# Last expert's rows: gathered sums, added in the eviction and scattered to the output

## The chip, the core and the metric

The kernel runs on one core of a Trainium2 chip. The metric is the device time of one execution in microseconds. The engines are named as in the profile: PE is TensorE, DVE is VectorE, ACT is ScalarE, POOL is GpSimd, SP is SyncE, which here only issues DMAs. One profiled execution shows what each engine did and when; its times count from the start of its span.

## What is computed

There are 1250 rows of 1024 values. A graph layer is followed by a layer of eight experts, of which each row uses two. Both are added to their input.

```python
edge_index = jnp.stack([src, dst])
x = x + _L0_gnn_ref(_layernorm(x, axis=-1), edge_weight, L0_gnn_bias, edge_index)
# experts, on hs = _layernorm(x):
router_logits = jnp.einsum('bth,eh->bte', hs, router_w)
topk_values, topk_indices = jax.lax.top_k(router_logits, 2)
topk_weights = jax.nn.softmax(topk_values, axis=-1)
h1 = jax.nn.gelu(jnp.einsum('bth,efh->btef', hs, w1) + b1, approximate=False)
expert_outputs = jnp.einsum('btef,ehf->bteh', h1, w2) + b2
mixed_output = sum over the two chosen experts of expert_output * topk_weight
x = x + mixed_output
```

The last two lines are shortened into words. The output is the 1250 rows of x.

## The kernel before

The first half of the span (to about 285 us) computes the graph layer and the router in ten tiles of 128 rows, here called token tiles. Each token tile's result, x after the graph layer, goes to the DRAM array `acc`, its normalised rows to the DRAM array `rows`, and one entry per chosen expert (row to gather, row to add to, weight) to the DRAM array `lists`, sorted by expert.

The second half works on expert tiles of up to 128 entries. With these inputs the experts get 315, 282, 300, 320, 320, 301, 330 and 332 rows, so each has three tiles and there are 24, numbered 0 to 23: tiles 18 to 20 are those of expert 6, tiles 21 to 23 those of expert 7, the last. `last` is 23. All engines run a loop over the tiles, each in its own written order, and wait for each other with semaphores:

- POOL: `gather(i+3)` copies the gather indices of a tile from its entries and gathers its 128 rows from `rows` into `xs` (in `arena`) with an indirect DMA. `add_rows(i)` waits until the add of tile i-1 has landed (`y_added`), copies the destinations to `dest_i`, waits for `y_done`, and adds the tile `yout` to `acc` with an indirect DMA (line 506). `gather(24)` and `gather(25)` gather rows of no use, which the uniform loop still waits for.
- PE: `layer1(i+1)`, `turn_rows(i+2)` (8 transposes, needs the gather of tile i+2), `layer2(i)` (24 matmuls into `psA`), `turn_h(i+1)`. After the loop comes `layer2(23)`.
- DVE: `sum_h(i+1)`, `split_h(i+1)`, `copy_rows(i+2)`, `sum_y(i)` (line 1086: `psA`/64 plus bias into `ysum`, the tile `xln`), `copy_h(i+1)`, which `layer2(i+1)` needs. In the first tile of an expert it also splits the next expert's weights.
- ACT: `gelu(i+1)`, `high_rows(i+2)`, the loads of entries, and `gated(i)` (line 656: `ysum` times the row's weight into `yout`; needs `ysum_done` and the landing of the add of tile i-1).
- SP: after all weight loads it copies the ten token tiles of `acc` to `out` (lines 389 to 398), DRAM to DRAM. Each copy waits until all adds are in that can still change its rows; `needed` holds that number of adds for each copy, from the count of expert 7's rows up to that token tile.

Of the kernel before, what the change touches and what calls it, by code (L numbers as in the profile page):

```python
# [21 lines left out]
ALU = mybir.AluOpType  # L22
# [8 lines left out]
P = 128  # L31
N = 1250
# [30 lines left out]
TILES_MAX = (2 * N + E * (P - 1)) // P  # L63
# [35 lines left out]
def build_program(nc, x, src, dst, edge_w, bias, router, w1u, w2u, b1, b2, c16, c32, ci, cl, out):  # L99
    ctx = ExitStack()  # L100
    with ctx:
# [49 lines left out]
        wsum = xln2[:]  # L151
# [60 lines left out]
        dest_i = sb("dest_i", [P, 1], I32)  # L212

# [14 lines left out]
        for name in """k32_in consts_in edges_in biases_in ffn_bias_in pads_set codes_set quant_done edges_turned  # L228
# [9 lines left out]
                       ysum_done y_done dest_done y_added out_done  # L238
# [53 lines left out]
        def _(sp):  # L292
# [19 lines left out]
            sp.dma_start(lists, cl).then_inc(S["lists_set"], 16)  # L312

# [81 lines left out]
            sp.wait_ge(S["y_added"], 16 * sp.value_load(needed[0:1, TILES - 1:TILES],  # L395
                                                        min_val=E - 1, max_val=TILES_MAX))
# [5 lines left out]
        def _(pool):  # L402
# [68 lines left out]
            pool.wait_ge(S["lists_set"], 16)  # L471
# [44 lines left out]
        def _(act):  # L516
# [154 lines left out]
            with act.Fori(0, last) as i:  # L671
# [12 lines left out]
                gated(i)  # L684
            gated(last)
# [5 lines left out]
        def _(dve):  # L691
# [247 lines left out]
            def rank_slots(t, h):  # L939
# [5 lines left out]
                c_rk.inc(dve.tensor_copy(before[0:1, t:t + 1], psK[0:1, E - 1:E]))  # L945
# [95 lines left out]
            T_(dve.tensor_scalar(cnts[:, 2, :], cnti[:], 1.0, None, ALU.max))  # L1041
            T_(dve.tensor_tensor_scan(cnts[:, 4, :], cnts[:, 3, :], cnts[:, 2, :], 0.0, ALU.mult, ALU.add))
            c_tab.inc(dve.tensor_scalar(before[:, TILES:TILES + 1], counts[:, E - 1:E], 1.0, None, ALU.max))
# [18 lines left out]
            dve.tensor_scalar(needed[:], needed[:], cnts[:, 4, E - 2:E - 1], None, ALU.add).then_inc(S["needed_done"], 1)  # L1062
# [49 lines left out]
            with dve.Fori(0, last) as i:  # L1112
# [6 lines left out]
                sum_y(i, e0)  # L1119
                copy_h(i + 1)  # L1120
                next_weights(e0, first_tile, range(RING + 2, UNITS))
            sum_y(last, E - 1)
# [262 lines left out]
```

## Time and profile before

| | us |
|---|---|
| median of 3 runs | 626.66 (624.83 to 627.53) |
| the profiled execution | 626.51 |
| its span | 624.7 |

The profiled execution takes 1.8 us more than its span. Busy shares of the span: PE 75%, DVE 56%, ACT 40%, POOL 31%. The mean granted clock of PE is 0.93 of full speed; its two levels are 1.2 and 2.4 GHz. These shares mix stages; the change is in the last 70 us. There PE is the busy engine until 600 us, and no engine computes after 605.3 us: the last 19 us are an indirect add to `acc` and copies from `acc` to `out`.

How the views are read: the chain of waits lists, in order of time, the work that ended last, each piece followed back to what released it. A timeline lists each instruction with its start, its duration and, in brackets, how long its engine stood idle before it and what ended that. The DMA view gives, for the DMAs issued in a stretch, their size and the time from issue to landing.

### The profile page before, as it was taken

Reading aid. Unit: us, or ns where it says so; the run is one execution under the profiler, and the core shown is the slowest. Engines: PE = TensorE matmul, PEld = TensorE weight load, DVE = VectorE, ACT = ScalarE, POOL = GpSimd, SP = SyncE. Lnnn points to the kernel's source line nnn. Section 1 sums busy time; section 2 is a strip of 40 time slices with the busy share of each in tenths; the row PEclk is TensorE's granted clock in tenths of the full one; section 3 lists DMA queues with packets and bytes.
Section 4 is the critical chain, followed back from the end, with each engine's and each line's share of the span. In section 5 each row is a group of like instructions: output and inputs, shape, how many; then the busy total and the mean of one; then the engine's idle time right before and its main releaser. Section 6 shows DMA issues by size and latency. Waiting matters only on the chain.

```text
span 624.7 us, 11196 instructions
## 1 busy us (share of the span) xinstructions
PE 466.3 (75%) x2629; PEld 246.4 (39%) x2630; DVE 351.6 (56%) x679; ACT 247.3 (40%) x386; POOL 191.2 (31%) x407
## 2 busy tenths in 40 slices
PE   1015276595998888940689999999999999999930
PEld 0013144342544445420345545445454445555410
DVE  4983377504777776654166664837566483753410
ACT  0399733212343333230163553636255363633210
POOL 5674000022444555542012232222232223233220
PEclk9999699898999999975689999999999999999985
DMA  4200043285788888530567596867959687535576
GB/s 148 34 1 2 19 116 79 70 257 163 229 229 220 212 216 228 162 135 11 193 200 238 134 302 170 274 185 212 301 132 303 155 249 210 106 90 95 140 168 194
DMA packets 41180, 102.80 MB, mean 165 GB/s; under 512 B 8988, under 2 KB 17934, under 8 KB 40974
## 3 DMA queue, kind: packets, MB, share of 16 engines
q1 hardware_dynamic: 27694, 69.84, 34.7%
q0 software_dynamic: 9280, 31.50, 23.1%
q10 hardware_dynamic: 4176, 1.11, 0.9%
q8 instruction: 13, 0.21, 0.1%
q14 instruction: 17, 0.14, 0.1%
HBM read 75.12 MB, written 28.42 MB: 166 GB/s over the span
## 4 chain that ended last, share of the span: by engine, by line
PE 38%; DMA 15%; issue 11%; DVE 11%; POOL 10%; ACT 9%; SPq 2%; POOLq 1%; ACTq 1%; DVEq 0%
PE psW L1286 15%; PE psA L1309 13%; DMA arena<-rows,gidx 11%; ACT arena L544 6%; PE psT L1144 4%; PE psW L1161 3%; DVE bn L701 3%; POOL nwt L427 2%; DMA xin<-x 2%; SPq L344 2%; POOL nwt L426 1%; PE psA L1161 1%; ACT xTs L529 1%; DVE arena L1001 1%; DVE xTs L898 1%
## 5 line engine op out<-in xcount | busy, mean ns | idle before, releaser
L1286 PE MATMUL psW<-arena,xTs 128*128 (+1 forms) x576 | 132.3, 387 | 3.7 <-DVE xTs L1069 3.6
L1309 PE MATMUL psA<-arena,xTs 128*128 (+1 forms) x576 | 128.2, 379 | 1.7 <-DVE xTs L1096 1.7
L1286 PEld LDWEIGHTS psW<-arena,xTs 128*128 128x128 f16 x576 | 56.4, 100 | 69.6 <-issue 7.0
L1309 PEld LDWEIGHTS psA<-arena,xTs 128*128 128x128 f16 x576 | 56.3, 98 | 64.4 <-DVE xTs L1096 1.9
L1232 PE MATMUL psA<-arena,xTs 128*128 128x512 f16 x240 | 58.8, 402 | 16.0 <-DVE xTs L898 12.0
L506 POOL DMA_INDIRECT acc<-xb,dest_i x24 | 42.1, 1753 | 79.3 <-ACT xb L656 78.4
L1109 DVE SCALAR_TENSOR_TENSOR arena<-staging,arena 128x1024 f32 x56 | 65.4, 1219 | 1.7 <-issue 1.2
L665 ACT ACTIVATE arena<-staging 128x1024 f32 (+1 forms) x56 | 54.5, 1047 | 22.1 <-DMA ents<-lists 22.1
L656 ACT ACTIVATE xb<-xln,ents 128x1024 f32<-128x1024 f32 x24 | 27.5, 1145 | 89.1 <-DMA ents<-lists 48.0
L1232 PE MATMUL psW<-arena,xTs 128*128 128x512 f16 x240 | 54.4, 379 | 4.6 <-DVE xTs L898 4.6
L1161 PE MATMUL psW<-arena,xTs 128*128 x176 | 28.1, 316 | 37.8 <-issue 22.4
L1086 DVE SCALAR_TENSOR_TENSOR xln<-psA,arena 128x1024 f32<-128x1024 f32 x24 | 29.3, 1222 | 39.9 <-PE psA L1309 39.9
L1078 DVE SCALAR_TENSOR_TENSOR xin<-psW,arena 128x512 f32<-128x512 f32 x24 | 16.5, 689 | 49.4 <-PE psW L1286 47.7
L1232 PEld LDWEIGHTS psA<-arena,xTs 128*128 128x128 f16 x240 | 23.9, 102 | 45.7 <-DVE xTs L898 14.0
L544 ACT ACTIVATE arena<-arena,whi 128x128 f16<-128x128 f16 (+1 forms) x140 | 41.1, 385 | 0.0
L1144 PE MATMUL psT<-k,arena 128*128 128x128 f32 x200 | 27.4, 281 | 18.3 <-DMA arena<-rows,gidx 18.3
L1069 DVE TENSOR_TENSOR xTs<-psT,xTs 128x1024 f16<-128x1024 f32 x25 | 30.6, 1225 | 16.1 <-ACT xTs L650 15.9
L501 POOL COPY dest_i<-ents 128x1 int32 x24 | 6.7, 277 | 104.2 <-DMA acc<-xb,dest_i 104.2
L642 ACT ACTIVATE xb<-xin 128x512 f32<-128x512 f32 x24 | 15.1, 630 | 58.1 <-DVE xin L1078 58.1
L1161 PEld LDWEIGHTS psW<-arena,xTs 128*128 128x128 f16 x176 | 19.1, 109 | 46.9 <-issue 40.4
L583 ACT ACTIVATE staging<-arena,ab 128x1024 f32<-128x1024 f32 x10 | 12.4, 1240 | 58.7 <-POOL ab L433 58.7
L447 POOL DMA_INDIRECT lists<-ent,slot_i x20 | 20.2, 1011 | 49.0 <-DVE slot_i L950 45.9
(167 smaller groups left out, 623.0 us busy)
## 6 DMA issues: line engine op xcount, KB each, us to landing
staging<-w1u SPq DMA_DIRECT2D x32, 512.0 KB, 5.2
staging<-w2u SPq DMA_DIRECT2D x32, 512.0 KB, 5.8
xb<-bias SPq DMA_DIRECT2D x10, 512.0 KB, 6.0
xb<-x POOLq DMA_DIRECT2D x10, 512.0 KB, 5.6
acc<-arena SPq DMA_DIRECT2D x10, 512.0 KB, 3.8
rows<-staging SPq DMA_DIRECT2D x10, 512.0 KB, 5.5
out<-acc SPq DMA_DIRECT2D x9, 512.0 KB, 5.1
arena<-staging SPq DMA_DIRECT2D x64, 64.0 KB, 2.4
```

Of the source, the lines that this page charges most:

```text
L506: pool.indirect_dma_start(acc, bass.IndirectOffsetOnAxis(ap=dest_i[:, 0:1], axis=0), yout, None, compute_op=ALU.add).then_inc(S["y_added"] ...
L544: ins = act.activation(hot4[:, k, :], hot4[:, k, :], ACT.Copy, scale=w4[:, k:k + 1])
L656: act.activation(yout, ysum, ACT.Copy, scale=ents[:, bass.ds(i & 7, 1), 2:3].rearrange("p a n -> p (a n)").bitcast(F32)).then_inc(S["y_don ...
L665: act.activation(to, staging[:, u, :], ACT.Copy, scale=SCALE).then_inc(S["hi_done"], 1)
L1069: dve.tensor_tensor(xsT[:, 1], psT[:], xsT[:, 0], ALU.subtract).then_inc(S["xsT_copied"], 1)
L1086: dve.scalar_tensor_tensor(ysum, psA[:].rearrange("p a n -> p (a n)"), 1.0 / SCALE, bias2, ALU.mult, ALU.add).then_inc(S["ysum_done"], 1)
L1109: dve.scalar_tensor_tensor(base[:, 1, :], staging[:, u, :], SCALE, base[:, 0, :], ALU.mult, ALU.subtract).then_inc(S["lo_done"], 1)
L1144: ins = pe.transpose(psT[:, k, :], row_tile[:, k * P:(k + 1) * P], ident32)
L1161: ins = pe.matmul(to, code1h[:, r, k, c, :], hot4[:, :, c, :], start=(start and k % 2 == 0 and c == 0), stop=False, skip_group_check=True)
L1232: ins = pe.matmul(psG[h][:, b * HALF:(b + 1) * HALF].rearrange("p (s n) -> p s n", n=P), xT[:, h, part, k, :], wT[:, k, b * SHI // 2:(b + ...
L1286: ins = pe.matmul(psH, xsT[:, part, k, :], slot[:, wpart, k // 2, cols], start=(k == 0 and part == 0 and wpart == 0), stop=(k == KB - 1 an ...
L1309: ins = pe.matmul(psA[:, b, :], hT[:, part, f, :], slot[:, wpart, 4 + f, b * HALF:(b + 1) * HALF], start=(f == 0 and part == 0 and wpart = ...
```

## The change

Expert 7's tiles no longer add to `acc`. In place of that:

- The copies from `acc` to `out` wait for expert 6's rows only: `needed` counts tiles 0 to 17 plus the tiles of expert 6 up to a token tile's rows. The first four copies wait for 19 adds, the next three for 20, the last three for 21 (before: three for 22, four for 23, three for 24).
- Before it computes on a tile of expert 7, POOL gathers the tile's rows of `acc` into `sofar` (`take_sofar`, an indirect DMA), computes `base` = bias times weight plus `sofar` in two passes over 128x1024 values (`base_of`), and DVE's eviction computes `psA` times weight/64 plus `base` straight into `yout` (`finish_y`). ACT's `gated` is left out for these tiles.
- POOL scatters `yout` to `out` (`put_rows`), once all ten copies have landed, and ignores destinations beyond row 1249.
- Expert 7 has at least two tiles in the tables (two more small DVE instructions). SP copies 128 rows of x behind `acc` at the start, since padding entries of the last expert now read there. ACT's and DVE's loops are split into one over tiles 0 to 20 and one from 21 on; POOL's loop over tiles 0 to 20 raises four more semaphores.

```diff
-                tiles_needed = sp.value_load(needed[0:1, bass.ds(t, 1)], min_val=E - 1, max_val=TILES_MAX)
+                tiles_needed = sp.value_load(needed[0:1, bass.ds(t, 1)], min_val=E - 2, max_val=TILES_MAX)
...
+            def take_sofar(i):
+                pool.tensor_copy(dest_i[:], ents[:, bass.ds(i & 7, 1), 1:2].rearrange("p a n -> p (a n)")
+                                 ).then_inc(S["dest_done"], 1)
+                pool.wait_ge(S["dest_done"], i + 1)
+                pool.sem_inc(S["pool_passed"], 1)
+                pool.indirect_dma_start(sofar, None, acc, bass.IndirectOffsetOnAxis(ap=dest_i[:, 0:1], axis=0)
+                                        ).then_inc(S["sofar_in"], 16)
+
+            def base_of(i, nth):
...
+                pool.tensor_scalar(gate64[:], gate, 1.0 / SCALE, None, ALU.mult)
+                pool.tensor_scalar(base, ffn_bias[:, (E - 1) % 4, F:F + D], gate, None, ALU.mult
+                                   ).then_inc(S["gated_b"], 1)
+                pool.wait_ge(S["gated_b"], i + 1)
+                pool.wait_ge(S["sofar_in"], 16 * nth + 16)
+                pool.sem_inc(S["pool_passed"], 1)
+                pool.tensor_tensor(base, base, sofar, ALU.add).then_inc(S["base_done"], 1)
...
+            def put_rows(i):
+                pool.wait_ge(S["y_added"], 16 * i)
...
+                pool.wait_ge(S["ysum_done"], i + 1)
+                pool.sem_inc(S["pool_passed"], 1)
+                pool.indirect_dma_start(out, bass.IndirectOffsetOnAxis(ap=dest_o[:, 0:1], axis=0), yout, None,
+                                        bounds_check=N - 1, oob_is_err=False).then_inc(S["y_added"], 16)
...
-            with pool.Fori(0, last) as i:
+            with pool.Fori(0, rest) as i:
                 gather(i + 3)
                 add_rows(i)
...
-            add_rows(last)
+            pool.wait_ge(S["ffn_bias_in"], 32 * E)
+            pool.wait_ge(S["y_added"], 16 * rest)
+            take_sofar(rest)
+            with pool.Fori(0, more) as nth:
+                i = rest + nth
+                base_of(i, nth)
+                take_sofar(i + 1)
+                gather(i + 3)
+                pool.wait_ge(S["out_done"], 16 * TILES)
+                put_rows(i)
+            base_of(last, more)
+            pool.wait_ge(S["out_done"], 16 * TILES)
+            put_rows(last)
+            pool.wait_ge(S["y_added"], 16 * last + 16)
...
+            def finish_y(i, e):
+                dve.wait_ge(S["l2_done"], i + 1)
+                dve.wait_ge(S["base_done"], i + 1)
+                dve.wait_ge(S["y_added"], 16 * i)
+                dve.sem_inc(S["dve_passed"], 1)
+                dve.scalar_tensor_tensor(yout, psA[:].rearrange("p a n -> p (a n)"), gate64[:, 0:1], base,
+                                         ALU.mult, ALU.add).then_inc(S["ysum_done"], 1)
```

`rest` is 21 and `more` is 2 here.

The first place is POOL's loop over the tiles, as it is run for tiles 21 and 22. Before, the gather of three tiles ahead stands first (`gidx`, then `rows` into `arena`), then the add of this tile:

```order
L481 COPY gidx<-ents 128x1
L485 DMA arena<-rows,gidx 128x1024 [waits gidx_done]
L500 REGISTER_ALU
L501 REGISTER_ALU [waits y_added]
L501 ISA
L501 COPY dest_i<-ents 128x1
L503 REGISTER_ALU
L506 DMA acc<-xb,dest_i 1378x1024 [waits dest_done,y_done]
L509 REGISTER_ALU
L509 COMPARE_AND_BRANCH
```

After, for the same tiles, the loop starts with the passes of `base_of` (here from the copy of the weight) and the start of `take_sofar(i+1)`; `xin` is `base`, `xln2` is `sofar`:

```order
L532 COPY gate_c<-ents 128x1
L534 REGISTER_ALU
L537 TENSOR_SCALAR gate64<-gate_c 128x1 [waits gate_copied]
L538 TENSOR_SCALAR xin<-arena,gate_c 128x1024
L541 ISA [waits gated_b]
L543 TENSOR_TENSOR xin<-xin,xln2 128x1024 [waits sofar_in]
L523 REGISTER_ALU [waits base_done]
L523 ISA
L523 COPY dest_i<-ents 128x1
```

and goes on with the gather of `sofar`, then the gather of three tiles ahead, then the scatter to `out`:

```order
L527 DMA xln2<-acc,dest_i 128x1024 [waits dest_done]
L486 ISA
L488 REGISTER_ALU [waits ents_in]
L489 REGISTER_ALU [waits xs_done]
L490 REGISTER_ALU [waits xs_in]
L490 ISA
L490 COPY gidx<-ents 128x1
L494 DMA arena<-rows,gidx 128x1024 [waits gidx_done]
L549 REGISTER_ALU [waits out_done]
L550 ISA [waits y_added]
L550 COPY dest_o<-ents 128x1
L555 DMA out<-xb,dest_o 1250x1024 [waits dest_o_done,ysum_done]
```

So the gather of three tiles ahead, first in the loop before, stands behind the two passes, their wait for `sofar_in`, and another indirect DMA.

The second place is DVE's eviction of `psA` and the instruction behind it in the loop, `copy_h`, which the next `layer2` waits for. Before:

```order
L1086 REGISTER_ALU [waits y_done,l2_done]
L1086 REGISTER_ALU
L1086 ISA
L1086 SCALAR_TENSOR_TENSOR xln<-psA,arena 128x1024
L1096 COPY xTs<-psW 128x2x512 [waits ht_done]
```

After, in the loop that starts at tile 21:

```order
L1168 REGISTER_ALU [waits base_done,l2_done]
L1170 SCALAR_TENSOR_TENSOR xb<-psA,gate64,xin 128x1024 [waits y_added]
L1180 COPY xTs<-psW 128x2x512 [waits ht_done]
L1189 COMPARE_AND_BRANCH
L1191 REGISTER_ALU
```

The eviction no longer waits for ACT (`y_done`) but for POOL's `base_done` and for the landing of the DMA before (`y_added`), and the copy stays behind it.

## Rows read from the trace of the kernel before

**Rows 1.** Chain that ended last, 500 to 625: start, us, engine, tile, line.
```profile
587.24 5.19 PE psA L1309 x24
...
592.73 1.24 DVE xln L1086
...
594.25 1.16 ACT xb L656
...
596.22 7.75 DMA acc<-xb,dest_i
...
604.16 1.16 ACT xb L656
...
605.92 1.82 POOLq L101
```

**Rows 2.** SP's timeline, 590 to 625: start, us, queue, line, operation, count.
```profile
591.04 4.38 SPq L393 DMA_DIRECT2D out<-acc  x3
...
616.64 0.55 SPq L393 DMA_DIRECT2D out<-acc  x1
...
619.93 0.54 SPq L397 DMA_DIRECT2D out<-acc  x1
```

**Rows 3.** DMA view, 616 to 625: KB each, us from issue to landing.
```profile
out<-acc SPq DMA_DIRECT2D x1, 392.0 KB, 4.4
```

**Rows 4.** POOL's timeline, 572 to 580.
```profile
572.86 1.60 POOL L506 DMA_INDIRECT acc<-xb,dest_i  x1 [4.95 <-ACT xb L656]
...
576.86 0.99 POOL L485 DMA_INDIRECT arena<-rows,gidx  x1 [0.81 <-POOL gidx L481]
579.22 0.18 POOL L501 COPY dest_i<-ents 128x1 int32 x1 [1.37 <-DMA acc<-xb,dest_i]
```

**Rows 5.** PE's, then DVE's timeline, 580 to 602.
```profile
586.20 1.04 PE L1144 MATMUL psT<-k,arena 128*128 128x128 f32 x8
...
594.61 5.35 PE L1309 MATMUL psA<-arena,xTs 128*128 128x512 f16 x24 [1.74 <-DVE xTs L1096]
...
582.19 0.68 DVE L1096 COPY xTs<-psW 128x1024 f16<-128x1024 f16 x1
...
600.00 1.23 DVE L1086 SCALAR_TENSOR_TENSOR xln<-psA,arena 128x1024 f32<-128x1024 f32 x1 [5.45 <-PE psA L1309]
```

**Rows 6.** DMA view near 572.9, 596.2 and 606.1: adds, us to landing.
```profile
acc<-xb,dest_i POOLq DMA_INDIRECT x1, 6.1
...
acc<-xb,dest_i POOLq DMA_INDIRECT x1, 7.7
...
acc<-xb,dest_i POOLq DMA_INDIRECT x1, 10.3
```

**Rows 7.** DMA view near 565.2 and 506.8: gathers, us to landing.
```profile
arena<-rows,gidx POOLq DMA_INDIRECT x1, 4.7
...
arena<-rows,gidx POOLq DMA_INDIRECT x1, 9.0
```

**Rows 8.** POOL's timeline, 0 to 9.
```profile
0.71 0.31 POOL L403 MEMSET xln<- 128x256 int32 x1 [0.29 <-POOLq L1378]
...
1.21 6.95 POOL L405 IOTA staging<- 128x8192 int16 x1
```

**Rows 9.** Chain that ended last, 280 to 334.
```profile
290.78 2.00 DMA ents<-lists
...
298.44 1.98 PE psT L1144 x8
...
302.77 7.97 PE psW L1286 x24
...
315.43 6.76 PE psW L1286 x24
```

**Rows 10.** Windows of 1 us: busy us, PEclk (granted), DMA share, GB/s.
```profile
605.00:606.00 1.00, 0.00 (x0) 0.00 (x0) 0.00 (x0) 0.31 (x1) 0.00 (x0) 0.52 1.22 393
```

**Rows 11.** DVE's timeline, 286 to 291.
```profile
286.56 0.16 DVE L1041 TENSOR_SCALAR cnts<-cnti 1x8 f32<-1x8 int32 x1
...
289.92 0.18 DVE L1058 SCALAR_TENSOR_TENSOR ftab<-tf 1x31 int32<-1x31 f32 x1
```

More of the change, by code:

```diff
@@ L150, in build_program @@
         xln2 = sb("xln2", [P, D], F32)
-        wsum = xln2[:]
+        sofar = xln2[:]
+        base = xin[:, 0, :]
         xTs = sb("xTs", [P, 3, 2, KB, P], F16)
@@ L510, in _ @@
+            with pool.Fori(0, rest) as i:
                 gather(i + 3)
                 add_rows(i)
-            add_rows(last)
+                pool.sem_inc(S["gate_copied"], 1)
+                pool.sem_inc(S["gated_b"], 1)
+                pool.sem_inc(S["base_done"], 1)
+                pool.sem_inc(S["dest_o_done"], 1)
+            pool.wait_ge(S["ffn_bias_in"], 32 * E)
[8 more added lines that the diff above has]
+                put_rows(i)
@@ L670, in _, with tile_of @@
             split_high_units(0, range(RING))
-            with act.Fori(0, last) as i:
+            def tile_of(i, gate):
                 e, _, first_tile = experts_of(act, i)
@@ L683, in _ @@
                     split_high_units(e_next, range(RING))
-                gated(i)
-            gated(last)
+                if gate:
+                    gated(i)
+            rest = act.value_load(last_tile[0:1, E - 2:E - 1], min_val=E - 2, max_val=TILES_MAX - 2) + 1
+            with act.Fori(0, rest) as i:
+                tile_of(i, True)
+            with act.Fori(rest, last) as i:
+                tile_of(i, False)
             act.wait_ge(S["ents_in"], 16 * (last + 4))
@@ L1041, in _ @@
             T_(dve.tensor_scalar(cnts[:, 2, :], cnti[:], 1.0, None, ALU.max))
+            T_(dve.tensor_scalar(cnts[:, 2, E - 1:E], cnts[:, 2, E - 1:E], 2.0, None, ALU.max))
+            c_tab.inc(dve.tensor_scalar(last_more[:], cnts[:, 2, E - 1:E], -1.0, None, ALU.add))
             T_(dve.tensor_tensor_scan(cnts[:, 4, :], cnts[:, 3, :], cnts[:, 2, :], 0.0, ALU.mult, ALU.add))
-            c_tab.inc(dve.tensor_scalar(before[:, TILES:TILES + 1], counts[:, E - 1:E], 1.0, None, ALU.max))
+            c_tab.inc(dve.tensor_scalar(before[:, TILES:TILES + 1], counts[:, E - 2:E - 1], 1.0, None, ALU.max))
             c_tab.inc(dve.tensor_scalar(last_tile[:], cnts[:, 4, :], -1.0, None, ALU.add))
@@ L1110, in next_weights, with tile_of @@
                                                  ALU.mult, ALU.subtract).then_inc(S["lo_done"], 1)
-            with dve.Fori(0, last) as i:
+            def tile_of(i, evict):
                 e0, e1, first_tile = experts_of(dve, i)
@@ L1118, in _ @@
                 next_weights(e0, first_tile, range(RING, RING + 2))
-                sum_y(i, e0)
+                evict(i, e0)
                 copy_h(i + 1)
                 next_weights(e0, first_tile, range(RING + 2, UNITS))
-            sum_y(last, E - 1)
+            rest = dve.value_load(last_tile[0:1, E - 2:E - 1], min_val=E - 2, max_val=TILES_MAX - 2) + 1
+            with dve.Fori(0, rest) as i:
+                tile_of(i, sum_y)
+            with dve.Fori(rest, last) as i:
+                tile_of(i, finish_y)
+            finish_y(last, E - 1)
         @block.tensor
```

29 lines of the change are left out of this document (23 added, 6 removed).

## The prediction

> **What bounds the kernel now.** The views were read in this order: the chain of waits, to see what ends last; the timelines of the last 70 us, to see what each engine waits for there; the DMA view, for landings. In the chain the reader is to see where PE stops ruling [rows 1]: the matmuls of tile 22 from 587.24, an eviction on DVE, the gating on ACT, then the add of tile 22, 7.75 us from issue to landing, then ACT's gating of tile 23 at 604.16, released by that landing, and the last add at 605.92. From there only DMAs are left. SP issues three copies from 591.04 on, some 1.9 us apart, and the last three only from 616.64 to 619.93 [rows 2], when the add of tile 23 has landed. The last copy takes 4.4 us to land [rows 3], so all is in at 624.3, and the span ends 0.4 us later. The last matmul of the kernel is over at 600.0; DVE's last eviction runs from 600.00 to 601.23 [rows 5]. So the tail behind the last eviction is 624.7 - 601.2 = 23.5 us. That is what the change attacks.
>
> **What goes.** ACT's gating of tiles 21 to 23, the adds of these tiles and all copies behind tile 23. What stands behind the last eviction afterwards is one scatter. POOL's indirect DMA starts 0.8 us after its release (ACT ends at 595.4, the DMA starts at 596.22 [rows 1]); the wait behind a landing is the 0.4 us from above. The landing of a plain scatter of 4 KB rows is not in this trace. Its nearest rows are the gather at 4.7 us [rows 7] and the add at 6.1 us [rows 6]; it lies near the gather, since it too moves each row once, and I take 4.7, with 6.1 as the upper end and the plain copy's 4.4 [rows 3] as the lower. The new tail is 0.8 + 4.7 + 0.4 = 5.9 us in place of 23.5: 17.6 us less. The question is how late the last eviction gets.
>
> **Copies under expert 6's tiles.** The ten copies move to the adds of tiles 18, 19 and 20. They meet these adds and the gathers. An add lands after 6.1 us alone, 7.7 with three copies before it and 10.3 in the thick of four [rows 6]. For the add of tile 20, issued at 572.86 and landed at 579.1 before [rows 4], I take the middle of 6.1 and 10.3, 8.2: landed at 581.1, with the range 579 to 583.2. A gather for tile 23, issued at about 565.2, may take 9.0 instead of 4.7 [rows 7] and then lands at 574.2, shortly ahead of its transposes at about 574.5 (11.7 us before those of tile 24 [rows 5]). So PE is covered until its `layer1(23)` ends at 586.2; if a gather took over 9.3 us there, the excess would fall into the idle time found next.
>
> **The first tile of expert 7.** POOL waits for the landing at 581.1. A copy and the start of an indirect DMA take 0.18 + 0.81 us and its issue 0.99 [rows 4], 2.0 together. The gather of `sofar` so starts at 582.1, beside the last three copies. Between 4.7 and 9.0 [rows 7] I take the middle, 6.9: landed at 589.0. The bias pass runs before that and is hidden. The sum pass is not. No POOL pass over 1024 values is in the trace. A pass that only writes costs 6.95 us for 8192 elements, 0.85 ns each, and a 256-element fill takes 0.31 us [rows 8]. One stream of 1024 is thus 0.9 + 0.1 = 1.0 us, which bounds both passes from below. With each operand its own stream the sum pass has three, 2.8 us, and the bias pass two, 1.9 us: the upper bounds. I take 2.0 for the sum pass (two reads, writing hidden) and 1.1 for the bias pass (one). `base_done` then is at 589.0 + 0.3 + 2.0 = 591.3.
>
> The Trainium skill (GPSIMD Engine Reference, section 3, Performance versus the Vector engine) says to use VectorE for elementwise work and gives 4497 ns for a GpSimd `tensor_tensor` of 2048 values. No row here shows such a pass; by that figure 1024 values would be 2.2 us, an estimate that makes the sum below 0.2 us longer: the second time that the pass counts, it stays within the slack.
>
> **What now is late.** DVE evicts tile 21 at 591.3 instead of 581.05, and `copy_h(22)` behind it, at 582.19 before [rows 5], follows. But a later step decides. In POOL's order `gather(24)` stands behind the passes and behind `take_sofar(22)`. Before it was issued at 576.86 [rows 4]. Now: 591.3 + 2.0 for `take_sofar(22)`, + 1.0 to its own start, = 594.3, and + 4.7 = 599.0. PE's `turn_rows(24)`, at 586.20 before [rows 5], has to wait for it, although the rows are of no use, and `layer2(22)` stands behind. PE is idle for some 12.6 us. In the trace, with no matmul since 599.96, the granted clock is 0.52 in the microsecond from 605 [rows 10], the lower level. At the lower level, at the start of the expert stage, the eight transposes took 2.0 us, and the 24 matmuls 8.0 and 6.8 [rows 9], in place of 0.9 and 5.2 [rows 1, 5]. So 2.0 for the transposes and 7.4, the middle, for the matmuls: `layer2(22)` ends at 599.0 + 2.0 + 7.4 = 608.4, 16 us later than before.
>
> **To the end.** The eviction of tile 22 starts 0.3 us later and takes 1.2: 609.9. The copy and the matmuls of tile 23 start 1.9 us after the start of the eviction (592.73 and 594.61 [rows 1, 5]), at 610.6, and take 5.35 [rows 5]: 616.0. On POOL the scatter of tile 22 starts at 609.9 + 0.8 = 610.7, is issued by 611.7 and lands at 615.4. `base_of(23)` follows the issue: two short instructions of 0.2, 1.1, 2.0 and some 0.5 between them, 4.0 in all: 615.7. These three things are within 0.6 us of each other. The last eviction runs from 616.3 to 617.5. With the new tail of 5.9 the span is 623.4: the last eviction comes 16.3 us later, the tail is 17.6 us shorter. The profiled execution lies 1.8 us above its span, which gives **625.2 us** against 626.51, and that one lies 0.15 below the median. So the forecast is 0.2% below before.
>
> **Edits at nothing.** The two added DVE instructions cost up to 0.2 us each, in a chain that ends at 290.10 [rows 11]; the loads of entries wait for the router's lists until 290.78 [rows 9], which covers them. If that cover were gone, they would cost 0.3 us. The copy of x rows is issued on SP at about 6.8 us and delays one bias load by 0.6 us, which is wanted much later. The four semaphore instructions of POOL in each loop and the second copy of the loops fall into idle time of POOL (1.37 us before its copy at 579.22 [rows 4]) and of DVE and ACT.
>
> **Rivals.**
> 1. *The gathers and adds do not feel the copies.* For it: the copies are issued 1.9 us apart, so the queues have gaps. Against: 10.3 us for the last add. The add of tile 20 lands at 579.1 (-2.0) and `sofar` after 4.7 (-2.2): 621.0 us, faster by 0.9%.
> 2. *The clock doesn't fall in PE's gap.* -1.1 for the transposes and -2.2 for the matmuls: 621.9. Against: rows 10.
> 3. *POOL is the bound.* Its passes cost their upper bounds and the scatter costs what the add does, issue 1.6 instead of 1.0 [rows 4] and landing 6.1. Sum pass of tile 21: +0.8. Then `base_of(23)`: +0.6 for the issue, +0.8 and +0.8, less 0.3 of slack, +1.9. Last landing: +1.4. Together +4.1: 629.3 us, slower by 0.4%. It decides once `base_of` takes over 4.3 us.
> 4. *The indirect DMAs are slowed to the seen ends*, in expert 7's first tile: the add +2.1, `sofar` +2.1, `gather(24)` up to 9.0, +4.3: 633.7, slower by 1.1%. It decides when the three together lose over 1.3 us to the sum above, where the gain is gone.
>
> **How the numbers follow.** Chances: the forecast 0.43, rival 1 0.20, rival 2 0.07, rival 3 0.18, rival 4 0.12. What a measurement of this kernel can tell from no change is about 0.5%, 3.1 us: 623.5 to 629.8. Faster by more: rivals 1 and 2 and a little of the forecast's lower side, 0.30. Slower by more: rival 4, half of rival 3 and a little of the forecast's upper side, 0.26. Between: 0.44. The range 620.5 to 631.5 takes in rivals 1 to 3 and leaves out most of rival 4.
>
> **What would show it.** In the profile after: four copies from about 558, three from 568 to 571 and three from about 581; `take_sofar` starting at 582; a gap of PE of 12 to 13 us ahead of the eight transposes near 599, with a granted clock of 0.5 behind it; the last eviction near 616 and one scatter behind it; the chain going through POOL's sum pass and `gather(24)`. The forecast is wrong if PE's gap is under 9 us or over 16, if POOL's passes over 1024 values take under 1 us or over 3, if the scatter lands in under 4 us or over 6, or if anything ahead of 557 us moves by over a microsecond.

## The result and the profile after

| | before | after |
|---|---|---|
| median of 4 executions, us | 625.92 | 634.34 |
| runs, us | 624.83 to 627.53 | 633.85 to 636.47 |
| profiled execution / its span, us | 626.51 / 624.7 | 633.85 / 632.0 |
| end of the last eviction, us | 601.2 | 620.6 |
| from there to the end of the span, us | 23.5 | 11.4 |

The changed kernel takes 1.0139 of the time before (in brackets, here and below, the 95% interval) [1.0104, 1.0174]: 1.4% longer, where the prediction said 0.2% shorter, and outside its range of 620.5 to 631.5. The last eviction comes 19.4 us later (forecast 16.3), and the tail behind it is 12.1 us shorter (forecast 17.6): +7.3 us of span.

**The middle came out near the forecast**, in part since misses offset each other. This is the chain that ended last, after the change, from the landing of tile 20's add to `layer2(22)` (start, us, what); it answers to [rows 1].

```profile
571.49 8.62 DMA acc<-xb,dest_i
...
581.37 8.29 DMA xln<-acc,dest_i
...
589.84 2.35 POOL xin L543
...
595.55 5.05 DMA arena<-rows,gidx
...
600.65 1.97 PE psT L1235 x8
602.62 6.35 PE psA L1400 x24
```

The add lands after 8.6 us (forecast 8.2), `sofar` after 8.3 (6.9). Then the sum pass on POOL, and behind it on POOL's queue `take_sofar(22)` and at last `gather(24)`, whose rows nobody uses. It starts at 595.55 (forecast 594.3). PE's timeline (columns as in [rows 5]) shows the gap of 15.7 us that it leaves; before, the transposes followed at 586.20 without a gap.

```profile
579.63 5.34 PE L1377 MATMUL psW<-arena,xTs 128*128 x24
600.65 1.97 PE L1235 MATMUL psT<-k,arena 128*128 128x128 f32 x8 [15.68 <-DMA arena<-rows,gidx]
602.42 6.55 PE L1400 MATMUL psA<-arena,xTs 128*128 x24
608.80 0.61 PE L1387 MATMUL psW<-k,xb 128*128 128x128 f16 x8
611.16 5.35 PE L1400 MATMUL psA<-arena,xTs 128*128 128x512 f16 x24 [1.76 <-DVE xTs L1180]
```

The granted clock in this gap, by windows of 2 us (busy us of PE, instructions, PEclk, DMA share, GB/s):

```profile
586.00:588.00 2.00, 0.00 (x0) 0.94 0.89 324
588.00:590.00 2.00, 0.00 (x0) 0.50 0.26 108
...
602.00:604.00 2.00, 2.00 (x7) 0.50 0.00 0
604.00:606.00 2.00, 2.00 (x9) 0.79 0.04 1
606.00:608.00 2.00, 2.00 (x11) 1.00 0.00 0
```

PE had ended `layer1(23)` at 585.0. From 588 on the clock is at 0.50, its lower level (1.2 of 2.4 GHz), and it is back at 1.00 at 606: the transposes take 1.97 us (forecast 2.0), the matmuls 6.55 (7.4). `layer2(22)` ends at 609.0, 0.6 us behind the forecast.

**The end did not.** POOL's timeline from the scatter of tile 22 to that of tile 23:

```profile
611.41 1.01 POOL L555 DMA_INDIRECT out<-xb,dest_o  x1 [1.42 <-DVE xb L1170]
612.42 0.20 POOL L532 COPY gate_c<-ents 128x1 int32 x1
612.82 0.22 POOL L537 TENSOR_SCALAR gate<-gate_c 128x1 f32<-128x1 f32 x1 [0.20 <-POOL gate_c L532]
613.12 2.86 POOL L538 TENSOR_SCALAR xin<-arena,gate_c 128x1024 f32<-128x1024 f32 x1
616.25 2.34 POOL L543 TENSOR_TENSOR xin<-xin,xln 128x1024 f32<-128x1024 f32 x1 [0.27 <-POOL xin L538]
618.93 0.18 POOL L550 COPY dest_o<-ents 128x1 int32 x1 [0.34 <-POOL xin L543]
621.48 1.05 POOL L555 DMA_INDIRECT out<-xb,dest_o  x1 [2.37 <-DVE xb L1170]
```

And DVE's, the last two evictions:

```profile
609.23 1.28 DVE L1170 SCALAR_TENSOR_TENSOR xb<-psA,gate,xin 128x1024 f32<-128x1024 f32 x1 [4.30 <-PE psA L1400]
...
619.30 1.28 DVE L1170 SCALAR_TENSOR_TENSOR xb<-psA,gate,xin 128x1024 f32<-128x1024 f32 x1 [8.19 <-POOL xin L543]
```

`base_of(23)` takes 6.2 us from 612.42 to 618.60 (forecast 4.0), so the last eviction waits for POOL and not for PE, whose matmuls were over at 616.5. Then the scatter starts at 621.48 and lands. The DMA view near 621.5 (us from issue to landing) has the scatter:

```profile
out<-xb,dest_o POOLq DMA_INDIRECT x1, 3.3
```

And the view of line 102, the end of the block, has the DRAIN that closes POOL's queue (three durations in ns, first and last start in us):

```profile
L102 POOLq DRAIN  x1: 6855/6855/6855, 624.9 to 624.9; - x1
```

The scatter has landed at 624.8, after 3.3 us, 1.4 less than forecast. But 6.86 us of a DRAIN on POOL's queue follow it, and the span ends at 632.0. Before, POOL had such a DRAIN too (line 101 there); the last add in POOL's timeline stands under it:

```profile
L101 POOLq DRAIN  x1: 13817/13817/13817, 605.9 to 605.9; - x1
```

```profile
606.14 1.59 POOL L506 DMA_INDIRECT acc<-xb,dest_i  x1 [1.77 <-ACT xb L656]
```

It ended at 619.7, while SP's copies still ran, and didn't set the end. The last line of [rows 1], `605.92 1.82 POOLq L101`, is the start of this DRAIN; the prediction read it as the last add, which starts at 606.14. The sum of the differences to the forecast's span of 623.4 is 0.6 (up to `layer2(22)`), 2.5 (2.2 of them in `base_of(23)`) and 5.5 (the tail, 11.4 instead of 5.9) = 8.6 us, which is the 632.0.

One thing makes spans hard to compare: the start of `layer1(23)` lies between 579.5 and 583.0 us in executions whose code ahead of it is the same. So each kernel is given with its time from there to the end of the span, called *to the end*: 43.7 us before (624.7 - 581.02) and 52.4 after (632.0 - 579.63). That is +8.7; the part ahead moved by -1.4. Each such value is of one execution, and landings differ between executions too: the add of tile 20 took 8.6 us here and 9.9 in `no_last_scatter`, whose code is the same up to there. So differences of 1 to 3 us in this measure are weak by themselves, and the ratio of the times to those of the kernel before, over all executions, stands beside it.

### The profile page after: what moved, and what is told of

Read it like the earlier page. It is cut to its first block, busy times and chain, and to the rows that moved or that the text cites. A ratio compares the mean times of both kernels' runs of the same rounds, so it can differ in the third digit from the quotient of the medians.

```text
span 632.0 us, 11338 instructions
## 1 busy us (share of the span) xinstructions
PE 468.8 (74%) x2629; PEld 247.4 (39%) x2630; DVE 351.9 (56%) x681; ACT 244.0 (39%) x383; POOL 209.4 (33%) x425
## 4 chain that ended last, share of the span: by engine, by line
PE 30%; DMA 17%; issue 13%; DVE 12%; POOL 11%; ACT 11%; SPq 2%; ACTq 1%; POOLq 1%; DVEq 0%
PE psA L1400 12%; DMA arena<-rows,gidx 11%; PE psW L1377 9%; ACT arena L610 5%; PE psW L1252 3%; PE psT L1235 3%; DVE bn L774 3%; POOL nwt L436 2%; DMA xin<-x 2%; POOL nwt L435 2%; PE psA L1252 1%; ACT xTs L595 1%; DMA acc<-xb,dest_i 1%; DVE arena L1074 1%; DVE xTs L971 1%
## 5 line engine op out<-in xcount | busy, mean ns | idle before, releaser
L515 POOL DMA_INDIRECT acc<-xb,dest_i x21 | 37.2, 1772 | 65.5 <-ACT xb L722 65.5
L722 ACT ACTIVATE xb<-xln,ents 128x1024 f32<-128x1024 f32 x21 | 24.0, 1145 | 70.4 <-DMA ents<-lists 36.4
L1161 DVE SCALAR_TENSOR_TENSOR xln<-psA,arena 128x1024 f32<-128x1024 f32 x21 | 25.7, 1222 | 31.1 <-PE psA L1400 31.1
L1323 PEld LDWEIGHTS psA<-arena,xTs 128*128 128x128 f16 x240 | 23.9, 102 | 44.5 <-DVE xTs L971 12.6
L1235 PEld LDWEIGHTS psT<-k,arena 128*128 128x128 f32 x200 | 24.0, 148 | 40.8 <-DMA arena<-rows,gidx 38.1
L510 POOL COPY dest_i<-ents 128x1 int32 x21 | 4.3, 205 | 97.9 <-DMA acc<-xb,dest_i 97.9
L431 POOL TENSOR_SCALAR nwt<-mv 128x2 f32<-128x2 f32 (+1 forms) x12 | 2.7, 226 | 102.5 <-DVEq L790 102.3
```

Of the source, the lines that this page charges most:

```text
L515: pool.indirect_dma_start(acc, bass.IndirectOffsetOnAxis(ap=dest_i[:, 0:1], axis=0), yout, None, compute_op=ALU.add).then_inc(S["y_added"] ...
L722: act.activation(yout, ysum, ACT.Copy, scale=ents[:, bass.ds(i & 7, 1), 2:3].rearrange("p a n -> p (a n)").bitcast(F32)).then_inc(S["y_don ...
L1161: dve.scalar_tensor_tensor(ysum, psA[:].rearrange("p a n -> p (a n)"), 1.0 / SCALE, bias2, ALU.mult, ALU.add).then_inc(S["ysum_done"], 1)
L1235: ins = pe.transpose(psT[:, k, :], row_tile[:, k * P:(k + 1) * P], ident32)
L1323: ins = pe.matmul(psG[h][:, b * HALF:(b + 1) * HALF].rearrange("p (s n) -> p s n", n=P), xT[:, h, part, k, :], wT[:, k, b * SHI // 2:(b + ...
```

## Experiments on the end: the DRAIN and POOL's passes

All are edits of the changed kernel, but where said otherwise. The first asks whether the DRAIN is a fixed time or belongs to the last scatter.

```diff
-            pool.wait_ge(S["out_done"], 16 * TILES)
-            put_rows(last)
-            pool.wait_ge(S["y_added"], 16 * last + 16)
+            pool.wait_ge(S["ysum_done"], last + 1)
```

> The changed kernel without the scatter of tile 23: the rows of the last tile are not written, POOL only waits for DVE's last eviction (over at 620.6 in the changed kernel's trace). Three theories of what happened in the 11.4 us between that eviction and the end of the span (632.0). (a) POOL's DRAIN at the end of the program is tied to its last indirect DMA, about 10 us from its issue: the one left then is that of tile 22, issued at 611.4, so DRAIN is over by about 622 and the span ends at 621 to 622. (b) DRAIN costs POOL some 6.9 us at the end whatever came before: span about 627.5. (c) The scatter itself is slow (its data land late): span 621 too, but then DRAIN in this trace is short and in the changed kernel the landing takes up the time.

Measured 630.1 us, 1.0078 [1.0050, 1.0105]; to the end 48.9. POOL's timeline has its last indirect DMA:

```profile
612.02 1.01 POOL L555 DMA_INDIRECT out<-xb,dest_o  x1 [2.06 <-DVE xb L1168]
```

The view of line 102 has the DRAIN:

```profile
L102 POOLq DRAIN  x1: 6773/6773/6773, 621.4 to 621.4; - x1
```

Beginning 8.4 us after the issue of POOL's last DMA has ended, the DRAIN still takes 6.8 us. It isn't the tail of the last scatter: theory (b) holds, theories (a) and (c) fall. If it is a fixed time behind POOL's last instruction, POOL should come to it before the landing. So the second lets SP wait for the landing:

```diff
+            sp_last = sp.value_load(last_tile[0:1, E - 1:E], min_val=E - 1, max_val=TILES_MAX - 1)
+            sp.wait_ge(S["y_added"], 16 * sp_last + 16)
+            sp.sem_inc(S["sp_passed"], 1)
...
-            pool.wait_ge(S["y_added"], 16 * last + 16)
```

> The changed kernel with the wait for the last landing on SP instead of POOL, so that POOL's DRAIN starts right behind the issue of the last scatter (622.5) and not at its landing (624.8). If DRAIN's end is tied to the indirect DMA's issue, nothing changes: span 632.0. If DRAIN takes a fixed 6.9 us from its own start, the span ends at 629.5, 2.3 us earlier.

Measured 631.66 us, 1.0109 [1.0066, 1.0152]; to the end 49.5, 2.9 less, of which 2.4 lie behind the last eviction (9.0 us in place of 11.4), where 2.3 were expected. The intervals of the two ratios overlap, so the gain in time isn't clear of the noise; the place of the DRAIN is. POOL's timeline, its last DMA:

```profile
621.07 1.05 POOL L558 DMA_INDIRECT out<-xb,dest_o  x1 [2.37 <-DVE xb L1172]
```

And the view of line 102:

```profile
L102 POOLq DRAIN  x1: 8143/8143/8143, 620.8 to 620.8; - x1
```

The record opens while the scatter is still being issued (until 622.1) and closes at 628.9: 6.8 us behind the issue, beside the landing. The third is an edit of the kernel before: the last three copies are left out, so the rows from 896 on aren't written, and POOL waits for the landing of its last add, as after the change.

```diff
-            with sp.Fori(0, TILES - 1) as t:
+            with sp.Fori(0, TILES - 3) as t:
...
-            start = P * (TILES - 1)
-            sp.wait_ge(S["y_added"], 16 * sp.value_load(needed[0:1, TILES - 1:TILES],
-                                                        min_val=E - 1, max_val=TILES_MAX))
-            sp.dma_start(out[start:N, :], acc[start:N, :]).then_inc(S["out_done"], 16)
-            sp.wait_ge(S["out_done"], 16 * TILES)
+            sp.wait_ge(S["out_done"], 16 * (TILES - 3))
...
+            pool.wait_ge(S["y_added"], 16 * last + 16)
```

> The kernel before without its last three copies from acc to out (the rows from 896 on are not written), and with POOL waiting for the landing of the last add. The last add lands at about 616.4. If POOL's DRAIN takes 6.85 us from the moment POOL has nothing left, as in the changed kernel and in the one without its last scatter, it now stands in the open: span about 623.5, nearly what the kernel before takes, so that its last three copies cost almost nothing because they run beside this DRAIN. Rival: the DRAIN of the kernel before ended 12 us behind the issue of the last add (619.7) and would do so here: span 620.

Measured 624.57 us, 0.9983 [0.9967, 0.9999]; to the end 41.4, only 2.3 less than with all ten copies. The view of the block's end:

```profile
L101 POOLq DRAIN  x1: 6604/6604/6604, 614.1 to 614.1; - x1
```

So where POOL waits for the landing of its last add, its DRAIN stands in the open behind that landing in the kernel before too, and leaving out the three copies wins 2.3 us and not the 7.9 from the last add's landing (616.4) to theirs (624.3). Of the 2.3, 1.1 come from the last add, which lands after 9.2 us in place of 10.3. This run makes two edits at once: without the wait, POOL's DRAIN might have ended sooner, so it doesn't price the copies alone. It shows the core of the error: the tail that the change attacks held 23.5 us, but some 7 of them come back as soon as POOL is the engine that ends last.

Next, why the bias pass takes 2.86 us. It is costed with a constant in place of the per-partition weight (so expert 7's bias is weighted with 0.5):

```diff
-                pool.tensor_scalar(base, ffn_bias[:, (E - 1) % 4, F:F + D], gate, None, ALU.mult
+                pool.tensor_scalar(base, ffn_bias[:, (E - 1) % 4, F:F + D], 0.5, None, ALU.mult
```

> The changed kernel with the bias pass on POOL times a constant 0.5 instead of the row's weight (the rows of expert 7 come out with another bias), so that the pass reads one tensor and no scalar per partition. It took 2.87 us, more than the pass with two tensors, 2.34. If the scalar per partition is the cost, the pass falls to 1.1 to 1.4 us and the last eviction comes 1.5 us earlier; if a tensor_scalar pass is slow on POOL as such, it stays at 2.8 to 2.9 and nothing moves.

Measured 634.97 us, 1.0143 [1.0113, 1.0173]. POOL's timeline, the passes of tile 22:

```profile
602.60 2.78 POOL L538 TENSOR_SCALAR xin<-arena 128x1024 f32<-128x1024 f32 x1
605.65 2.34 POOL L543 TENSOR_TENSOR xin<-xin,xln 128x1024 f32<-128x1024 f32 x1 [0.27 <-POOL xin L538]
```

The operand is worth 0.1 us. A pass of POOL over 1024 fp32 values with a scalar takes 2.8 us, and one with two tensors 2.34. The second lies near the estimate of 2.2 us worked out from a figure of the Trainium skill (GPSIMD Engine Reference, section 3, Performance versus the Vector engine). Section 4.1, Engine selection, of the same page of the Trainium skill calls passes with one input on GpSimd roughly line-rate, next to two-input ones at half of VectorE's speed; here the pass with one tensor is the slower one on POOL, and the measurement decides.

## Experiments on the middle: what sets the gap

**The order on POOL.** `gather(i + 3)` goes first in POOL's loop over expert 7's tiles:

```diff
             with pool.Fori(0, more) as nth:
                 i = rest + nth
+                gather(i + 3)
                 base_of(i, nth)
                 take_sofar(i + 1)
-                gather(i + 3)
```

> The changed kernel with the gather of three tiles ahead moved to the front of POOL's loop for expert 7's tiles, ahead of the passes and of the gather of the sums. Theory that PE's gap comes from where this gather stands: transposes of tile 24 at about 585 instead of 600.65, layer2 of tile 22 at about 594.6 (behind DVE's eviction of tile 21) instead of 602.4, last eviction some 5 us earlier (POOL's passes then bound it), span about 627. Rival, that POOL's chain of passes alone sets the end: layer2 moves, but the last eviction moves by less than 2 us, span 630 or more.

Measured 631.89 us, 1.0088 [1.0059, 1.0117]; to the end 49.6, 2.8 less where 5 were expected (by the ratios 3.2). PE's timeline:

```profile
595.21 1.97 PE L1235 MATMUL psT<-k,arena 128*128 128x128 f32 x8 [6.84 <-DMA arena<-rows,gidx]
597.98 7.03 PE L1400 MATMUL psA<-arena,xTs 128*128 x24 [0.79 <-DVE xTs L1180]
604.84 0.61 PE L1387 MATMUL psW<-k,xb 128*128 128x128 f16 x8
610.73 7.47 PE L1400 MATMUL psA<-arena,xTs 128*128 128x512 f16 x24 [5.27 <-DVE xTs L1180]
```

The gap falls from 15.7 to 6.8 us, so the useless gather did gate the loop. But the next eviction waits for POOL's passes instead, until 608.78; PE gets a second gap, and its clock falls again (7.47 us for the last matmuls). Most of the win is lost to this wait.

**POOL's passes.** Both become one `scalar_tensor_tensor` on DVE:

```diff
-                base_of(i, nth)
+                pool.wait_ge(S["base_done"], i + 1)
...
+                dve.wait_ge(S["sofar_in"], 16 * nth + 16)
+                dve.sem_inc(S["dve_passed"], 1)
+                dve.scalar_tensor_tensor(base, ffn_bias[:, (E - 1) % 4, F:F + D], gate_c[:, 0:1].bitcast(F32), sofar,
+                                         ALU.mult, ALU.add).then_inc(S["base_done"], 1)
```

> The changed kernel with both passes over 128x1024 taken off POOL: DVE makes base in one scalar_tensor_tensor ahead of each eviction; order of POOL's DMAs as changed. Theory that POOL's passes (2.87 and 2.34 us, 6.2 with what lies between) are on the chain twice: gather for tile 24 some 1 us earlier, and the last eviction waits for layer2 of tile 23 and no longer for POOL: 3.5 to 4 us earlier, span about 628. Rival, that the DMAs and PE's gap alone set it: at most 1 us, span 631.

Measured 632.87 us, 1.0111 [1.0069, 1.0154]; to the end 51.1, 1.3 less where 3.5 to 4 were expected (by the ratios 1.8, not clear of the noise). DVE's pass and the eviction behind it:

```profile
594.09 1.28 DVE L1155 SCALAR_TENSOR_TENSOR xin<-arena,gate_c,xln 128x1024 f32<-128x1024 f32 x1 [13.53 <-DMA xln<-acc,dest_i]
595.70 1.28 DVE L1161 SCALAR_TENSOR_TENSOR xb<-psA,gate,xin 128x1024 f32<-128x1024 f32 x1 [0.32 <-DVE xin L1155]
```

The pass is cheap: 1.28 us for what took POOL 5.2. But `gather(24)` still stands behind it (a gap of 16.4 us), and the first `sofar` came late in this execution. The last eviction now waits for PE and no longer for POOL. Each edit alone takes away one of two things that stand behind each other.

**Both**, with `gather(24)` ahead of the loop and `gather(i + 4)` at its end:

```diff
+            gather(rest + 3)
             with pool.Fori(0, more) as nth:
                 i = rest + nth
-                base_of(i, nth)
+                pool.wait_ge(S["base_done"], i + 1)
                 take_sofar(i + 1)
-                gather(i + 3)
                 pool.wait_ge(S["out_done"], 16 * TILES)
                 put_rows(i)
-            base_of(last, more)
+                with pool.If(more - nth > 1):
+                    gather(i + 4)
```

(and `dve_base`'s edit of DVE). The text on record compares it with `combined`, which was run earlier and follows below.

> The combined kernel without two of its four edits: the copies are not held back and POOL waits at the end. What is left is base on DVE and the gather for tile 24 issued early. Theory: without the hold the first sums land after 8 us and not 4.2, but the scatter of tile 21 finds the copies landed; the two offset each other in part. From layer1 of tile 23 to the end 47 us (combined 43.6, of which 2.7 are the wait's place). Rival, that the hold was worth all 4 us: 50.

Measured 626.3 us, 1.0009 [0.9985, 1.0033]; to the end 41.5 where 47 were expected. That is 10.9 less than the changed kernel, or 8.1 by the ratios, where the single edits gave 2.8 and 1.3, or 3.2 and 1.8. POOL's timeline has `gather(24)`, PE's the transposes that need it:

```profile
577.33 1.00 POOL L497 DMA_INDIRECT arena<-rows,gidx  x1 [0.81 <-POOL gidx L493]
```

```profile
586.66 1.04 PE L1234 MATMUL psT<-k,arena 128*128 128x128 f32 x8
```

So more than the sum is won, and the loss is gone, though this kernel still has the DRAIN in the open. Not all of it comes from the pairing. Here `gather(24)` also starts 4.2 us ahead of `layer1(23)`, and in `gather_first` 4.5 us behind its start, so that PE has no gap ahead of these transposes; what this earlier place is worth by itself no run shows.

**No copies.** All ten copies are left out, so only expert 7's rows are written:

```diff
-            with sp.Fori(0, TILES - 1) as t:
-                tiles_needed = sp.value_load(needed[0:1, bass.ds(t, 1)], min_val=E - 2, max_val=TILES_MAX)
-                sp.wait_ge(S["y_added"], 16 * tiles_needed)
...
-                pool.wait_ge(S["out_done"], 16 * TILES)
```

> The changed kernel without any copy from acc to out (only expert 7's rows are written). It prices what the copies do to the indirect DMAs beside them. Theory that they slow them: the adds of tiles 19 and 20 land after 6.1 to 6.3 us (9.3 and 8.6 in the changed kernel) and the first gather of sums after 4.4 (8.3), so that DVE evicts tile 21 about 5 us earlier from the start of layer1 of tile 23 (12.86 us there, 8 here), bounded by POOL's bias pass; the end follows by 4 to 5 us, 47.5 to 48.5 us from layer1 of tile 23 to the end of the span (52.4). Rival, that the gather of sums is slow in itself: it lands after 7 us or more.

Measured 626.19 us, 1.0013 [0.9990, 1.0035]; to the end 46.9, 5.5 less. POOL's timeline:

```profile
571.64 1.60 POOL L504 DMA_INDIRECT acc<-xb,dest_i  x1 [4.98 <-ACT xb L709]
578.07 0.18 POOL L512 COPY dest_i<-ents 128x1 int32 x1 [4.83 <-DMA acc<-xb,dest_i]
...
583.91 2.34 POOL L532 TENSOR_TENSOR xin<-xin,xln 128x1024 f32<-128x1024 f32 x1 [0.27 <-POOL xin L527]
```

The add lands 6.2 us after its start instead of 8.6, and `sofar` in 4.4 instead of 8.3, so that POOL's sum pass follows its bias pass at once. The first eviction of expert 7 starts 6.8 us behind the start of `layer1(23)` instead of 12.9. That is the price of the copies that the change puts there. Even without any copy the changed kernel only draws level by its median, and to the end it is still 3.2 us above the kernel before.

## Experiments towards a better version

Four more put the parts together. The first, on top of `both`, holds the last three copies back until the first `sofar` has landed, and lets SP do the final wait as above:

```diff
-            with sp.Fori(0, TILES - 1) as t:
+            with sp.Fori(0, 7) as t:
+                copy_out(t)
+            sp.wait_ge(S["sofar_in"], 16)
+            with sp.Fori(7, TILES - 1) as t:
+                copy_out(t)
```

> The changed kernel with four edits together: base made by DVE in one instruction; the gather for tile 24 issued before POOL waits for the adds; the last three copies held back until the first gather of sums has landed; the wait for the last landing on SP. Theory that the loss has three parts (DRAIN in the open, POOL's passes and order, copies beside the first gather of sums) and that each is met by its edit: no gap of PE over 5 us ahead of layer2 of tile 22, granted clock at 1.0 until 600; from the start of layer1 of tile 23 to the end of the span about 39 us (52.4 in the changed kernel, 43.7 in the one before), time about 621. Rival: PE's gap and the clock come back, because the gather of sums stays behind the landing of expert 6's last add: 45 us or more, time 627.

Measured 627.11 us, 1.0012 [0.9993, 1.0030]; to the end 43.6 where 39 were expected. `sofar` lands in 4.2 us, but the wait moved, as POOL's timeline shows:

```profile
599.35 0.19 POOL L542 COPY dest_o<-ents 128x1 int32 x1 [8.17 <-DMA out<-acc]
600.49 1.00 POOL L547 DMA_INDIRECT out<-xb,dest_o  x1 [0.96 <-POOL dest_o L542]
```

The scatter of tile 21 has to wait for the held copies, and the eviction of tile 22 for its buffer. So the second gives the evictions two buffers (in `staging`, free by then):

```diff
+                y2 = staging[:, bass.ds(i & 1, 1), :].rearrange("p a n -> p (a n)")
...
-                dve.wait_ge(S["y_added"], 16 * i)
+                dve.wait_ge(S["dest_o_done"], i)
```

> The kernel before this one (combined) with two buffers for the result of expert 7's tiles, so that DVE's eviction of a tile no longer waits for the landing of the scatter before it. Theory: in the combined kernel that landing holds the eviction of tile 22 by some 5 us, since the scatter of tile 21 waits for the held copies; with two buffers it is free: 34 us from layer1 of tile 23 to the end, time about 616. Rival: the scatters themselves are in a row behind the copies and set the end: at most 2 us gained.

Measured 623.86 us, 0.9970 [0.9952, 0.9988]; to the end 41.4 where 34 were expected. Now the last eviction waits for the third `sofar`, issued only at 604.29 behind the wait for the copies and `gather(25)`. The third puts `gather(25)` ahead of that wait:

```diff
                 take_sofar(i + 1)
+                with pool.If(more - nth > 1):
+                    gather(i + 4)
                 pool.wait_ge(S["out_done"], 16 * TILES)
                 put_rows(i)
-                with pool.If(more - nth > 1):
-                    gather(i + 4)
```

> The combined2 kernel with the gather of tile 25 ahead of the wait for the copies instead of behind the scatter of tile 21, so that it no longer stands between that scatter and the gather of sums of tile 23. Theory: that gather of sums (issued at 604.29, landed at about 609.2, and DVE's last eviction waited for it) comes 2.0 us earlier, and the end with it: 39.4 us from layer1 of tile 23 to the end (41.4), time about 622, faster than the kernel before by 0.6%. Rival: layer2 of tile 23, over at 608.4, takes its place at once: 0.5 us.

Measured 623.48 us, 0.9952 [0.9934, 0.9971]: faster than the kernel before by 0.5%, with 39.3 us to the end as expected. DVE's timeline has the three evictions:

```profile
591.08 1.28 DVE L1176 SCALAR_TENSOR_TENSOR staging<-psA,gate,xin 128x1024 f32 x1 [0.31 <-DVE xin L1170]
...
602.23 1.28 DVE L1176 SCALAR_TENSOR_TENSOR staging<-psA,gate,xin 128x1024 f32 x1 [0.78 <-POOL dest_o L542]
...
611.17 1.28 DVE L1176 SCALAR_TENSOR_TENSOR staging<-psA,gate,xin 128x1024 f32 x1 [0.31 <-DVE xin L1170]
```

POOL's has the first and the last scatter:

```profile
603.08 1.00 POOL L549 DMA_INDIRECT out<-staging,dest_o  x1 [1.27 <-issue]
...
613.65 0.99 POOL L549 DMA_INDIRECT out<-staging,dest_o  x1 [1.97 <-issue]
```

And the view of line 102 has the DRAIN:

```profile
L102 POOLq DRAIN  x1: 8078/8078/8078, 613.4 to 613.4; - x1
```

The last eviction ends at 612.4, 11.2 us later than before, and 9.3 us of tail follow, 6.8 of them the DRAIN behind the issue that ends at 614.6. The clock still falls (`layer2(22)` takes 8.13 us). The fourth keeps PE at work in its gaps, by 15 and 11 matmuls of no use in each of expert 7's tiles:

```diff
+                if fill:
+                    filler(15)
...
+            def filler(n):
+                for _ in range(n):
+                    pe.matmul(psR[:, 0:H_IOTA], ones, k16[:], start=True, stop=True)
```

> The combined3 kernel with matmuls of no use on PE in expert 7's tiles (15 of 384 columns ahead of layer2, 11 behind turn_h), whose result nobody reads, to keep PE from idling. It prices the fall of the granted clock: layer2 of tiles 22 and 23 took 7.04 us each in combined2 with the clock at 0.5 for a part, 5.34 with it at 1.0. Theory: both take 5.34, the end comes 2 to 3.4 us earlier than in combined3. Rival: layer2 no longer sets the end (DMAs do), 0 to 1 us.

Measured 622.88 us, 0.9958 [0.9938, 0.9977]. The timelines of PE, `layer2(22)`, and of DVE, the eviction behind it:

```profile
592.93 5.34 PE L1409 MATMUL psA<-arena,xTs 128*128 x24
```

```profile
600.16 1.28 DVE L1176 SCALAR_TENSOR_TENSOR staging<-psA,gate,xin 128x1024 f32 x1 [0.88 <-POOL dest_o L542]
```

The granted clock is 1.00 in every window of 2 us from 584 to 608, where `combined3` has 0.50 from 594 to 598, and `layer2(22)` takes 5.34 us. But the next eviction waits for the scatter and the copies all the same; from the start of the first `take_sofar` to the end it is 36.6 us with the fillers (583.04 to 619.6) and without (585.09 to 621.7). The start of `layer1(23)` is no marker here, since useless matmuls stand ahead of it. The ratios of the two kernels agree within their intervals: the fallen clock costs nothing that shows. The last run takes the hold out of the third version:

> The combined3 kernel without the hold of the last three copies. In the kernel called both, without the hold, the end came 41.5 us from the start of layer1 of tile 23, in combined (with the hold and with a cheaper wait at the end) 43.6. Theory: the hold costs more than it gives, since the scatter of tile 21 waits for the held copies and a second idle stretch of PE follows; without it the first sums land later (6.5 to 8.3 us instead of 4.2), but the last eviction comes 2 to 3 us earlier: 37 us from layer1 of tile 23 to the end (39.3 in combined3), time about 621, 0.8% under the kernel before. Rival: the slow first gather of sums costs what the copies gave back, 39 us and no difference to combined3.

Measured 623.95 us, 0.9957 [0.9935, 0.9978]. The hold shifts waits and doesn't win: without it the first `sofar` lands late (DVE's pass at 593.79, 11.9 us behind the start of `layer1(23)`, instead of 7.1 with it), and in return the copies are out of the scatters' way. To the end it is 41.7 against 39.3, but the two ratios are the same within their intervals, where 0.8% under the kernel before was expected.

## Why the prediction was wrong

The steps in the order of the prediction:

- *The bound before* (the last add and the copies behind it, a tail of 23.5 us) was read right but for one line: `605.92 1.82 POOLq L101` in [rows 1] isn't the last add but the start of POOL's DRAIN, which lay beneath the add and the copies until 619.7.
- *The new tail of 0.8 + 4.7 + 0.4 us*: this is the step that failed. Its last term, 0.4 us from a landing to the end, was taken from an end where SP finished last. Where POOL does, it is 0.1 + 6.86 + 0.2 us. The scatter's 4.7 us was 3.3, below the lower bound of 4.4 [rows 3]. With 0.9 ahead of the scatter in place of 0.8 the tail was 0.9 + 3.3 + 7.2 = 11.4 us and not 5.9. `sp_waits` shows the DRAIN by moving 2.4 us of it beside the landing, `no_last_scatter` and `before_7_copies` that it depends neither on the scatter nor on the change. The last term alone, 6.8 us too small, turns the forecast's -0.2% into about +0.9%; with the shorter scatter it is about +0.7%.
- *The bias pass*, 1.1 us with 1.9 as its upper bound, took 2.86: the bound, worked out from a pass that only writes with one stream for each operand [rows 8], was no bound. *The sum pass*, 2.0, took 2.34 and kept its bound of 2.8. With them rival 3's mechanism came true for the last tile (it decides from 4.3 us of `base_of` on, and this took 6.2) and put 2.5 us on the sum.
- *Add and gather under the copies*: 8.6 for 8.2 and 8.3 for 6.9 us, both within the ranges; `no_copies` shows that the copies are the cause. Rival 1 falls. Of rival 4 a part came: the add lost 0.4 us to the sum, `sofar` 1.4 and `gather(24)` 0.4, 2.2 together, over the 1.3 from which the gain is gone but far from the 8.5 at its ends; the earlier part's -1.4 hid most of it. That rival 4's 633.7 us is nearly the time measured is chance: it books 8.5 us on these three DMAs, and most of the loss came at the end.
- *`gather(24)` gates PE, and the clock falls*: shown, the one by `gather_first`, the other by the windows. Rival 2 falls. The gap was 15.7 us for 12.6, mostly since `layer1(23)` had ended 1.2 us sooner and the gather landed 1.6 us later; `layer2(22)` ended 0.6 us behind the forecast, its matmuls 0.9 faster than taken: that it came so close is in part luck.
- *The part ahead*: the prediction allowed it a microsecond. The first copy was issued at 555.9, where it has about 558, and `layer1(23)` came 1.4 us sooner. The spread of that marker in executions of the same early code is 3.5 us, so no edit need be behind it. Two of the prediction's own signs of being wrong came true: this one, and the scatter's landing in under 4 us.
- *The range* went wrong by the same step: each of the rivals changed a term that the sum had, and none asked whether the sum had all the terms of the new end.

Left open: what POOL does in its DRAIN, and why the one before took 12.0 us from the end of the last add's issue (607.7) to 619.7, where those with no copies in flight took 6.6 to 6.9. It is also the only one with an add in flight (landed at 616.4), and no run tells the two apart. Nor do the runs say why the part ahead of `layer1(23)` moves by some 3.5 us between executions.

## What to carry to other kernels

A tail that is cut off uncovers what runs beside it: before it is booked as a win, look at which engine would end last then and at what stands at the end of its queue in the profile, and let POOL issue its last work some 7 us before the others are done. POOL's queue is poor for passes that the loop waits for, since every gather behind them is late too; one fused pass on DVE cost a quarter of the two. And a prefetch whose rows nobody uses still holds up all that waits for it, so it belongs ahead of the waits or out of the loop.

## What the runs showed of the hardware

- POOL's DRAIN at the end of the kernel takes 6.6 to 6.9 us behind POOL's last instruction, with an indirect DMA just issued (`sp_waits`), just landed (the changed kernel) or 9 us old (`no_last_scatter`). In the kernel before, with an add and copies in flight, it is 12.0.
- A POOL pass over 128x1024 fp32 takes 2.79 us with a constant, 2.87 with a value per partition and 2.34 with two tensors; one DVE pass that does the work of both takes 1.28.
- Copies of 512 KB from DRAM to DRAM slow indirect DMAs beside them: an add from 6.2 to 8.6 us (9.8 in `both`), a gather of 128 rows of 4 KB from 4.4 to 8.3 (both undisturbed values in `no_copies`). A plain indirect scatter of 128 such rows lands in 3.3 to 4.4 us (`combined3`, `sp_waits`), where an undisturbed gather takes 4.1 or more and an add 6.1. The last scatter moves the 76 real rows of tile 23 alone and still takes 3.2 to 3.3.
